# Patch embedding of a ViT layer: token tiles taken per pair of images, and the place of the late value products

### What does this kernel compute?

```python
patches = x.reshape(B, C, nh, PATCH, nw, PATCH).transpose(0, 2, 4, 1, 3, 5)
patches = patches.reshape(B, nh * nw, C * PATCH * PATCH)
w = conv_w.reshape(D, C * PATCH * PATCH)
tokens = jnp.einsum('bnk,dk->bnd', patches, w) + conv_b
cls = jnp.broadcast_to(cls_token, (B, 1, D))
out = jnp.concatenate([cls, tokens], axis=1)
return out + pos_emb
...
h = jnp.concatenate([jnp.broadcast_to(cls_tok, (h.shape[0], 1, h.shape[2])), h], axis=1)
h = h + _L0_attn_ref(_layernorm(h, axis=-1), ...)
h = h + _L0_ffn_ref(_layernorm(h, axis=-1), ...)
```

### What does the change do?

A pair of images has 2 x 198 = 396 tokens. The first 192 tokens of both are now taken as three full tiles of 128 rows (18 products instead of 24): tokens 0 to 127 of the first image; a tile shared by tokens 128 to 191 of the first and of the second; tokens 0 to 127 of the second. The last six tokens of all 64 images, 384 in all, are three tiles of their own, multiplied once at the start (18 products), written to DRAM, and read back by a small transfer for each pair. Loads, embedding sums, layer norm moments and normalisation go by pair in two halves (one tile, then three), with a fourth buffer of `h`; `x` is held for two pairs. The patch products stand in seven slots of a pair (2, 2, 2, 5, 2, 4, 1 products) instead of ten (3, 3, 2, 3, 1 for each image). At the start TensorE waits for fewer presets. `keep_busy` counts from six slots earlier. Apart from this, the value products of the second and third group of heads are issued right behind the scores of their slot instead of behind the projections and transposes.

```diff
@@ -23,6 +23,9 @@
 T = 198
 T0, T1 = 128, T - 128
 TILES = ((0, T0), (T0, T1))
+KT = 192
+REST = T - KT
+RT = B * REST // 128
...
@@ -51,9 +54,14 @@
 VALUES_AT = {LAG + 3 + 2 * g: g for g in range(G)}
 M_HIGH_AT, M_LOW_AT, M_ROW_AT, M_SEND_AT = {5: 0}, {5: 0}, {7: 0}, {8: 0}
 O_AT, O_LATE_AT, ON_AT, WO_AT, RESIDUAL_AT, SPILL_AT = {18: 0}, {19: 0}, {20: 0}, {21: 0}, {22: 0}, {22: 0}
-LOAD_AT = {-46: 0}
-CONV_AT = {-38: (0, 3), -37: (3, 6), -36: (6, 8), -35: (8, 11), -34: (11, 12)}
-EMBED_AT, MOMENTS_AT, AGGREGATE_AT, RSTD_AT, NORMALISE_AT = {-33: 0}, {-33: 0}, {-32: 0}, {-30: 0}, {-29: 0}
+LOAD_AT, REST_AT = {-52: 0, -46: 1}, {-40: 0}
+CONV_AT = {-44: ((0, 0, 2),), -43: ((0, 2, 4),), -42: ((0, 4, 6),),
+           -38: ((1, 0, 5),), -37: ((1, 5, 6), (2, 0, 1)), -36: ((2, 1, 5),), -35: ((2, 5, 6),)}
+EMBED_AT, MOMENTS_AT, AGGREGATE_AT = {-39: 0, -34: 1}, {-39: 0, -33: 1}, {-38: 0, -32: 1}
+RSTD_AT, NORMALISE_AT = {-34: 0, -30: 1}, {-30: 0, -26: 1}
+HB = 4
+ROWS = ((0, 0), (0, 1), (1, 1), (1, 0))
+HALVES = ((0, 1), (1, 4))
...
@@ -135,9 +154,7 @@
 
 def past_conv(pair, s):
 
-    if not isinstance(pair[0], int):
-        return 0
-    return max(0, (pair_no(pair) - B // 2) * SLOTS + s + PAIRS - max(CONV_AT))
+    return max(0, (pair_no(pair) + 1 - B // 2) * SLOTS + s - max(EMBED_AT))
...
-        x = sb("x", [128, 2, KC, T])
-        h = [sb(f"h{c}", [128, 2, 2, D]) for c in range(3)]
+        x = sb("x", [128, 2, KC, 2 * KT])
+        rest = sb("rest", [128, RT, D])
+        h = [sb(f"h{c}", [128, 2, 2, D]) for c in range(HB)]
...
-            def load_x(image):
-                m, a = image_no(image), image[1]
-                after(sp, s_conv, m - 1)
-                sp.dma_start(x[:, a, :, :], dram["x"][bass.ds(m, 1)].rearrange("o p n -> p (o n)")
-                             .rearrange("p (c t) -> p c t", c=KC)).then_inc(s_x[a], 16)
+            def load_x(pair, a):
+                m = pair_no(pair) * 2 + a
+                after(sp, s_conv, pair_no(pair) * 3 - 3)
+                sp.dma_start(x[:, pair_no(pair) % 2, :, a * KT:(a + 1) * KT], dram["x"][bass.ds(m, 1)]
+                             .rearrange("o p n -> p (o n)").rearrange("p (c t) -> p c t", c=KC)).then_inc(s_x[pair_no(pair) % 2][a], 16)
...
+            def store_rest(t):
+                sp.wait_ge(s_rest_h, t + 1)
+                sp.dma_start(rest_rows[t * 128:(t + 1) * 128, :], rest[:, t, :]).then_inc(s_rest_out, 16)
+
+            def rest_of(pair):
+
+                q, c = pair_no(pair), h_buffer(pair)
+                sp.wait_ge(s_rest_out, 16 if (q + 1) * 2 * REST <= 128 else 16 * RT)
+                after(sp, *h_kept(pair, s_res))
+                sp.dma_start(h[c][KT - T0:T1, :, 1, :], rest_rows[q * 2 * REST:(q + 1) * 2 * REST, :]
+                             .rearrange("(a j) d -> j a d", a=2)).then_inc(s_rest_in[c], 16)
...
             def keep_h(pair):
 
                 c = buffer_of(pair)
                 after(sp, s_spill[c], uses_before(pair) * 96)
                 sp.wait_ge(s_h0, pair_no(pair) * 4 + 4)
-                sp.dma_start(hres[c][:, :, :, :], h[c][:, :, :, :]).then_inc(s_res[c], 16)
+                sp.wait_ge(s_rest_in[h_buffer(pair)], pair_no(pair) // HB * 16 + 16)
+                sp.dma_start(hres[c][:, :, :, :], h[h_buffer(pair)][:, :, :, :]).then_inc(s_res[c], 16)
 
             def spill_h(image):
...
-            load_x(((0, 0), 0))
+            load_rest_x(0, slice(0, 1))
+            load_x((0, 0), 0)
             for to, source in early:
...
                 sp.dma_start(to[:, :, :] if len(to.shape) == 3 else to[:, :], source).then_inc(s_const, 16)
+            store_rest(0)
+            load_rest_x(1, slice(1, RT))
...
-            over_pairs(sp, steps)
+            for r in range(-4, -1):
+                steps((0, r))
+            for t in range(1, RT):
+                store_rest(t)
+            over_pairs(sp, steps, -1)
...
-            def conv(image, first_product, last_product):
-
-                m, a = image_no(image), image[1]
-                for n in range(first_product, last_product):
-                    t, c = n // KC, n % KC
-                    at, rows = TILES[t]
-                    if n == 0:
-                        pe.wait_ge(s_x[a], pair_no(image[0]) * 16 + 16)
-                        after(pe, s_h0, m * 2)
-                    mm = pe.matmul(ps_c[0:rows, t * D:(t + 1) * D], x[:, a, c, at:at + rows], conv_w[:, c, :],
+            def conv(pair, unit, first_product, last_product):
+
+                q = pair_no(pair)
+                to = ps_c[:, (unit % 2) * D:(unit % 2 + 1) * D]
+                for c in range(first_product, last_product):
+                    if c == 0 and unit < 2:
+                        pe.wait_ge(s_x[q % 2][unit], q // 2 * 16 + 16)
+                        after(pe, s_h0, q * 4 + unit)
+                    mm = pe.matmul(to, x[:, q % 2, c, unit * 128:(unit + 1) * 128], conv_w[:, c, :],
                                    start=(c == 0), stop=(c == KC - 1))
-                if last_product == 2 * KC:
+                if last_product == KC:
                     mm.then_inc(s_conv, 1)
+
+            def conv_rest(tiles):
+
+                for t in tiles:
+                    to = ps_b[:, 0:D] if t == 2 else ps_o[:, t * D:(t + 1) * D]
+                    for c in range(KC):
+                        mm = pe.matmul(to, x_rest[t][:, c, :], conv_w[:, c, :], start=(c == 0), stop=(c == KC - 1))
+                    mm.then_inc(s_rest_ps, 1)
 
             def keep_busy(products):
...
@@ -609,6 +676,9 @@
                 for s in range(SLOTS):
                     for i, p in images_due(SCORES_AT, pair, s):
                         scores(i, p)
+                    for i, g in images_due(VALUES_AT, pair, s):
+                        if g > 0:
+                            values_of(i, g)
                     for q, t in pairs_due(QK_AT, pair, s):
                         qk_project(q, t)
                     for q, a in pairs_due(V_AT, pair, s):
@@ -616,15 +686,17 @@
                     for q, k in pairs_due(Z_AT, pair, s):
                         z_transpose(q, k)
                     for i, g in images_due(VALUES_AT, pair, s):
-                        values_of(i, g)
+                        if g == 0:
+                            values_of(i, g)
                     for i, _ in images_due(O_AT, pair, s):
...
                         on_transpose(i)
                     for i, _ in images_due(WO_AT, pair, s):
                         out_project(i)
-                    for i, products in images_due(CONV_AT, pair, s):
-                        conv(i, *products)
+                    for q, parts in pairs_due(CONV_AT, pair, s):
+                        for part in parts:
+                            conv(q, *part)
...
             pe.wait_ge(s_conv_w, 16)
+            pe.wait_ge(s_banks, BANKS)
+            pe.wait_ge(s_rest_x[0], 48)
+            conv_rest((0,))
+            for r in (-4, -3):
+                steps((0, r))
+            pe.wait_ge(s_rest_x[1], 64)
+            pe.wait_ge(s_rest_h, 1)
+            conv_rest(range(1, RT))
...
+            pe.wait_ge(s_rest_h, RT)
...
+            over_pairs(pe, steps, -2)
 
...
-            def embed_add(image):
-                m, (pair, a) = image_no(image), image
-                dve.wait_ge(s_conv, m + 1)
-                if a == 0:
-                    after(dve, s_res[buffer_of(pair)], uses_before(pair) * 16)
-                for t, (at, n) in enumerate(TILES):
-                    dve.tensor_tensor(h[buffer_of(pair)][0:n, a, t, :], ps_c[0:n, t * D:(t + 1) * D], embed[0:n, t, :],
-                                      ALU.add).then_inc(s_h0, 1)
...
+            def embed_add(pair, half):
+                q, c = pair_no(pair), h_buffer(pair)
+                if half == 0:
+                    dve.wait_ge(s_conv, q * 3 + 1)
+                    after(dve, *h_kept(pair, s_res))
+                    parts = ((0, 0, slice(0, T0), slice(0, T0)),)
+                else:
+                    dve.wait_ge(s_conv, q * 3 + 3)
+                    parts = ((0, 1, slice(0, 64), slice(0, 64)), (1, 1, slice(0, 64), slice(64, 128)),
+                             (1, 0, slice(0, T0), slice(0, T0)))
+                for a, t, to, of in parts:
+                    dve.tensor_tensor(h[c][to, a, t, :], ps_c[of, t * D:(t + 1) * D], embed[of, t, :], ALU.add)\
+                        .then_inc(s_h0, 1)
+
+            def moments(pair, half):
+                q, (at, end) = pair_no(pair), HALVES[half]
+                dve.wait_ge(s_h0, q * 4 + end)
+                if half == 1:
+                    dve.wait_ge(s_rest_in[h_buffer(pair)], q // HB * 16 + 16)
+                for u in range(at, end):
+                    a, t = ROWS[u]
+                    n = TILES[t][1]
+                    dve.bn_stats(stats[0:n, u, :], h[h_buffer(pair)][0:n, a, t, :]).then_inc(s_stats, 1)
...
@@ -1480,6 +1591,9 @@
```

(121 more changed lines are left out.)

60 lines of the change are left out of this document (30 added, 30 removed).

### What did one profiled run look like?

How to read it: one execution, slowest core, us unless ns; L and a number is a source line. 1 busy time by engine, 2 the same in 40 slices (tenths; PEclk the granted TensorE clock), 3 DMA queues, 4 the chain that set the end, 5 groups by cost and what they waited for, 6 DMA issues and landing times. The chain is left out here.

```text
span 1567.5 us, 41390 instructions
## 1 busy us (share of the span) xinstructions
PE 1485.4 (95%) x13094; PEld 1225.3 (78%) x13094; DVE 1180.9 (75%) x6064; ACT 656.0 (42%) x1465; POOL 834.9 (53%) x1950
## 2 busy tenths in 40 slices
PE   5789999999999999999999999999699999999978
PEld 4667777777777777777777777776599999999967
DVE  3478878888788878887888878754388888888851
ACT  1234455454544454444545454434333333333321
POOL 4335565556555555556555655543265666666530
PEclk9799999999999999999999999999899999999979
DMA  5566546655576546654666456430531111111110
GB/s 187 105 125 123 128 99 119 135 133 102 111 132 130 117 99 135 126 128 100 117 134 136 103 110 123 83 77 16 127 120 46 53 53 45 48 58 45 46 31 8
DMA packets 79092, 153.46 MB, mean 98 GB/s; under 512 B 12850, under 2 KB 53465, under 8 KB 78553
## 3 DMA queue, kind: packets, MB, share of 16 engines
q1 hardware_dynamic: 78906, 151.17, 44.8%
HBM read 59.47 MB, written 19.46 MB: 50 GB/s over the span
## 5 line engine op out<-in xcount | busy, mean ns | idle before, releaser
L654 ACT ACTIVATE probsT<-ps_t 128x536 f32<-128x536 f32 x384 | 236.2, 615 | 306.2 <-PE ps_t L545 306.2
L464 PE MATMUL ps_c<-conv_w,x 128*128 128x192 f32 (+1 forms) x1536 | 322.2, 342 | 20.6 <-POOL v L384 13.4
L771 DVE CUSTOM_DVE_ANT_0 junk<-ps_s,mask 70x198 f32<-70x198 f32 x768 | 272.6, 355 | 0.9 <-issue 0.9
L430 POOL TENSOR_TENSOR pool_carrier<-eps 1x1 f32<-1x1 f32 x384 | 70.7, 184 | 374.7 <-ACT probsT L654 374.7
L1032 POOL TENSOR_TENSOR hidden_lo<-hidden,hidden_hi 128x384 fp32r<-128x384 f32 x192 | 205.0, 1087 | 113.0 <-DVE hidden_hi L1170 113.0
L464 PEld LDWEIGHTS ps_c<-conv_w,x 128*128 128x128 f32 (+1 forms) x1536 | 227.4, 171 | 45.4 <-issue 22.5
L434 POOL TENSOR_SCALAR_AFFINE_SELECT probsT<-probsT 128x256 f32<-128x256 f32 (+1 forms) x768 | 251.3, 346 | 0.0
L769 DVE CUSTOM_DVE_ANT_0 junk<-ps_s,mask 128x128 f32<-128x128 f32 x768 | 219.6, 286 | 8.2 <-issue 6.0
L1118 ACT ACTIVATE hidden<-f_ps,b 128x384 f32<-128x384 f32 x192 | 112.2, 584 | 241.6 <-PE f_ps L1067 151.9
L1067 PE MATMUL f_ps<-f_zT,w_hi 128*128 128x384 f32 x576 | 182.2, 344 | 14.9 <-DVE f_zT L1163 14.9
L768 DVE MEMSET carrier<- 1x1 f32 x768 | 45.3, 59 | 188.1 <-PE ps_s L529 180.5
(11 more groups left out here) (154 smaller groups left out, 3022.1 us busy)
## 6 DMA issues: line engine op xcount, KB each, us to landing
x<-in_x SPq DMA_DIRECT2D x64, 594.0 KB, 5.7
qk<-qk_high SPq DMA_DIRECT2D x256, 148.5 KB, 5.4
qk<-qk_low SPq DMA_DIRECT2D x128, 148.5 KB, 7.2
hres<-h SPq DMA_DIRECT2D x32, 384.0 KB, 5.1
f_h<-h_patch SPq DMA_DIRECT2D x32, 288.0 KB, 2.9
out<-result SPq DMA_DIRECT2D x64, 96.0 KB, 1.6
h_patch<-hres SPq DMA_DIRECT2D x64, 91.5 KB
a<-in_a SPq DMA_DIRECT2D x2, 2880.0 KB
```

Of the source, the lines that this page charges most:

```text
L464: mm = pe.matmul(ps_c[0:rows, t * D:(t + 1) * D], x[:, a, c, at:at + rows], conv_w[:, c, :], start=(c == 0), stop=(c == KC - 1))
L654: act.activation(probsT[:, p_slot(image, p), :, :], ps_t[:, :, 0:T + T1], ACT.Exp, scale=SCALE)\
L771: dve.tensor_tensor_reduce(junk[0:T1, e, T0:T0 + T], ps_s[e][0:T1, T0:T0 + T], mask1[:, :], -1.0, 1e38, ALU.add, ALU.min, negmax[0:T1, a, ...
```

### How fast was the old version?

| | before |
|---|---|
| time, median of 3 runs | 1571.25 us (1569.9 to 1572.0) |
| time of the profiled execution | 1569.24 us |
| its span | 1567.5 us |
| TensorE busy | 1485.4 us, 95% |
| VectorE busy | 1180.9 us, 75% |
| ScalarE busy | 656.0 us, 42% |
| GpSimd busy | 834.9 us, 53% |
| mean DMA rate | 98 GB/s |

### What happened to the run time?

New time over old: 0.9914, so faster.

The changed kernel takes 1556.74 us (median, 1556.52 to 1557.22) beside 1570.58 us (1569.8 to 1572.0) for the kernel before on the same chip: a ratio of 0.9914, 95% interval 0.9900 to 0.9929. It is faster by 14 us, about a quarter of the 52 us forecast. In what follows ratios are always to the kernel before, run on the same chip; its medians beside the nine kernels measured lie between 1569.4 and 1570.6 us.

A forecast was written before the change was run, and what follows sets the result against it. TensorE was taken to bound phase one: 71 us saved, against 6.7 us of last-token and up to 4.4 us of filling products, left some 60; about 8 us of waits made it 52 less, 1519 us, range 1500 to 1545.

The forecast's parts named there:

- the 52 us forecast: Whole kernel: likeliest time 1519 us, 52 us less than before; chance of faster 0.91.
- the 29.8 us of the forecast: Steady stretch: new time per pair of images, down from 32.0 us, with VectorE busy for 26.0 us of it.
- The saving in TensorE's work, 2.2 us per pair: Steady stretch: a pair loses six of its 24 patch products, at 0.37 us each, 2.2 us.
- TensorE's waits for VectorE: Phase one: uneven slots make TensorE wait some tenths of a microsecond per pair, about 8 us over the phase.
- Transfers, put at nothing in the steady stretch: Steady stretch: transfers and the pipeline's longer lead should cost nothing there.
- A longer start: Start of the kernel: transfers and the pipeline's longer lead cost a few microseconds at most.
- The saving of 2.2 us counted for all 32 pairs: Phase one: 2.2 us off each of 32 pairs, 71 us before the costs set against it.
- The value products ahead of the projections: Each pair: waits for exponentials and mask, half a microsecond at four places, 64 us, about 1585 us; chance of slower 0.06.

### Why the prediction came out too good

**The direction was right, and the size was off by a factor of nearly four.** The main cause: TensorE, busy for 99.86 us of 100 before, stopped being the bound in the slots from which its work was taken (a pair of images has 12 slots, 0 to 11; all six products saved per pair stood in slots 4 to 8). It now waits 0.83 us per pair for VectorE to finish the rotation of the first projection's result, before the second projection can start, and on average 0.7 us for the small transfer of the row maxima, 19.6 us in the 400 us from 400 to 800, and a pair became shorter by 0.87 us, from 31.87 to 31.00, instead of about 2.2. With the transfer's wait taken away (pieces of the patch transfers whole, and issued behind the others) the kernel took 1539.1 us instead of 1556.7. So 17.7 us of the 38 us that are missing came back with it. With VectorE's row maxima made cheaper besides it took 1523.8 us; these 15.3 us are a bound for what VectorE costs, since that kernel leaves part of the work out (64 keys only). A pair then took 29.82 us, nearly the 29.8 us of the forecast, but that is partly luck: TensorE still waited 0.46 us in it, and the new place of the value products, which the forecast took for a danger and not for a saving, had made its work shorter by some 0.35 us.

- **The saving in TensorE's work, 2.2 us per pair (three products take 1.11 us, a pair loses six): right.** TensorE's busy time per pair, from its share of the 400 us and the period, was 31.85 us before, 29.83 with the patch tiles alone and 29.48 with the value products moved as well.
- **TensorE's waits for VectorE, put at some tenths of a microsecond per pair and about 8 us over the phase: the step that failed.** Over the whole run TensorE waited 28.2 us for the rotation. The 8 us came from a mean: VectorE waited for scores 4.9 us per pair, of which 2.7 would be left. But only 0.86 us of that stood in slots 4 to 8, where TensorE lost 2.2 us of work; 3.6 us stood in slots 2 and 3, where there had been a single patch product to take. In slots 4 to 8 VectorE goes from row maximum to row maximum with the output scaling and the rotation between them, and after the change 0.05 us of its idle time was left there. Two runs bear this out. With cheaper row maxima the wait for the rotation fell from 0.83 to 0.46 us per pair; the rest is the rotation's own length, 1.9 us, for which the second projection has to wait once the slot before has no patch products. With two products put back into that slot (and whole pieces in the patch transfers) TensorE's products no longer waited for it, but a pair gained only 0.31 us, because VectorE sets the pace in a slot that they were taken from. Moving the embedding sums and moments a slot earlier changed nothing (1555.7 us).
- **Transfers, put at nothing in the steady stretch: the other part of what failed, 17.7 us.** TensorE waited 15.6 us in all for the rows of the maxima. Each partition's part of a patch transfer became six pieces of 768 bytes, in the kernel's packet count 122,066 instead of 79,092, and shorter slots pushed the other transfers together in front of the row maxima's 9 KB, which followed them after 3.3 us instead of 6.0. Making the pieces whole gave 7.0 us; issuing the patch data behind the crowd gave another 10.6 us and ended the wait. The Trainium skill, page "DMA: Bandwidth & Descriptors", section "Queues, rings and completion order", says that each DMA engine takes the descriptors of a ring in their order; the trace agrees in that the 9 KB took 7.9 us from issue to use behind larger transfers in one pair, and held nobody up once a patch transfer of 576 KB that had stood ahead of them was issued later.
- **A longer start, put at a few microseconds at most: it was 10.5 us, by the first transpose of the row maxima.** The first scores came at 83.5 us instead of 71.9. Loading the second pair's data first did not help (82.0 us): VectorE then waited 10.9 us for the last tokens to come back from DRAM. What makes the start long stays open.
- **The saving of 2.2 us counted for all 32 pairs: too many.** Per pair the period fell only where patch products and all other work overlap, some 26 pairs; over the last eleven images, where filling products run, the kernel lost 0.8 us.
- **The value products ahead of the projections, named as the way to a slower kernel: the opposite.** With them back in their old place the kernel took 1563.6 us, 7 us more than with the change, half of the whole gain. From 400 to 800 us no wait for the mask appears in either order.

### What carries over to other kernels?

When one engine is busy throughout and another for four fifths, work taken from the first comes off the end only where the second has room: here 0.86 us of the 2.2 us taken from five slots met idle time of VectorE. Don't compare the two engines' means; look, slot by slot, where the saved work stood and whether the other engine idles in those slots. And when a pipeline's slots get shorter, the transfers in them move together: look up which small transfer stands last in the queue and how much of its slack was spent.

### What did the runs show of the hardware?

A transfer cut into six times as many pieces (768 bytes instead of 4,608 per partition) took 0.8 us longer to land, 7.5 instead of 6.7 us, though the queue's share of the DMA engines' time hardly differed (64.3% and 64.1% of the window from 400 to 800 us). For a small transfer behind it that was enough: the wait for it fell from 8.8 to 4.0 us in 400 us when the pieces were whole. The Trainium skill gives 512 bytes as the least size for full rate (page "DMA: Bandwidth & Descriptors", section "Specifications"); the nearly equal shares agree with that. That smaller pieces land later is what these two runs show.
